# Entry of a mixture-of-experts stage: the first two tiles' tokens picked by matmul from split rows, the list of tiles made later

### What does this kernel compute?

```python
x = x + gnn(layernorm(x), src, dst, edge_type)             # [625, 512]
xn = layernorm(x)
router_logits = xn @ router_w.T                            # [625, 16]
top_vals, top_idx = jax.lax.top_k(router_logits, 2)
weights = softmax(top_vals)
combine = zeros((625, 16)).at[arange(625)[:, None], top_idx].set(weights)
for each expert e:                                         # F = 1024
    hid = silu(xn @ gate_w[e]) * (xn @ up_w[e])
    acc = acc + combine[:, e][:, None] * (hid @ down_w[e])
return x + acc
```

### What was edited?

- The second layer norm is applied on ScalarE instead of VectorE, twice: xn and its high part xn_hi; VectorE then makes xn_lo.
- `early_masks` finds from the logits, ahead of the top-2 search, which tokens take expert 0 and expert 1. Their one-hot matrices `early_hot` pick the rows of tiles 0 and 1 on TensorE from xn_hi and xn_lo (10 matmuls of 512 columns a tile, `pick_tokens`), which are copied to SBUF and turned by transposes.
- Shares have a DRAM tensor of their own and a gather of their own. The gather of tile 2's tokens waits for the token rows, not for the shares.
- The loads of up 0 are issued ahead of the token store. The products of the slot names (p_slots) come after gate 1, and `turn_hidden(0)` after them.
- FIXED is 4: the loads of tiles 0 to 3 and of gate and up 4 do not need the list, and the list is computed on VectorE in two pieces, ahead of body(2) and behind it. Further tiles of experts 0 to 3 stand at the end of the list.
- xs_hi, xs_lo, hs_hi, hs_lo and some small tensors get other places.

```diff
-FIXED = 1
+FIXED = 4
...
-                    v.tensor_scalar(xn[:, t], x2[:, t], meanvar[:, t, 0:1], rstd[:, t:t + 1],
-                                    ALU.subtract, ALU.mult).then_inc(ln2_ready, 1)
+                    v.tensor_scalar(shift[:, t:t + 1], meanvar[:, t, 0:1], -1.0, rstd[:, t:t + 1],
+                                    ALU.mult, ALU.mult).then_inc(scale2_ready, 1)
+
+                def token_lows(t):
+                    dve.wait_ge(ln2_ready, t + 1)
+                    dve.wait_ge(xn_hi_ready, t + 1)
+                    v.tensor_tensor(xn_lo[:, t], xn[:, t], xn_hi[:, t].bitcast(F32), ALU.subtract)
...
+                def normal2(t):
+
+                    act.wait_ge(scale2_ready, t + 1)
+                    s.activation(xn[:, t], x2[:, t], ACT.Identity, bias=shift[:, t:t + 1], scale=rstd[:, t:t + 1]).then_inc(ln2_ready, 1)
+                    s.activation(xn_hi[:, t], x2[:, t], ACT.Identity, bias=shift[:, t:t + 1], scale=rstd[:, t:t + 1]).then_inc(xn_hi_ready, 1)
...
                     pool.wait_ge(ln2_stored, 32)
+                    gather(2)
                     pool.wait_ge(shares_stored, 16)
-                    for e in range(1, 4):
-                        gather(e)
+                    gather_shares()
+                    pool.wait_ge(slots_ready, 1)
+                    for e in range(2):
+                        q.indirect_dma_start(early_share_rows[:, e], None, share_dram,
+                                             bass.IndirectOffsetOnAxis(ap=early_rows[:, e:e + 1].bitcast(U32), axis=0)
+                                             ).then_inc(early_shares_loaded, 16)
+                    gather(3)
+                    gather_shares()
...
+                    def early_masks():
+                        first_two = logits[:, :, 0:2].rearrange("p t e -> p e t")
+                        link("dve", dve, v.tensor_tensor(above[:], logits[:].unsqueeze(1).to_broadcast([TP, 2, T, NX]),
+                                                         first_two.unsqueeze(3).to_broadcast([TP, 2, T, NX]), ALU.is_gt))
+
+                        link("dve", dve, v.tensor_tensor(above[:, 1, :, 0], logits[:, :, 0], logits[:, :, 1], ALU.is_ge))
+                        link("dve", dve, v.tensor_reduce(n_above[:].rearrange("p t e -> p e t"), above[:], AX.X, ALU.add))
+                        v.tensor_scalar(early_mask[:], n_above[:], 2.0, None, ALU.is_lt).then_inc(early_mask_ready, 1)
+
+                    def early_hots():
+                        dve.wait_ge(early_rank_full, 1)
+                        dve.wait_ge(early_mask_ready, 1)
+                        link("dve", dve, v.scalar_tensor_tensor(early_place[:], p_early.rearrange("p (t e) -> p t e", t=T), 1.0, early_mask[:], ALU.add, ALU.mult))
+                        for e in range(2):
+                            for t in range(T):
+                                i = v.tensor_scalar(early_hot[e][:, t], slot_iota[:], 1.0, early_place[:, t, e:e + 1], ALU.add, ALU.is_equal)
+                            i.then_inc(early_hot_ready, 1)
...
-                    next_inputs(1)
+                    early_masks()
+                    choose(0)
+                    early_hots()
+                    choose(1)
+                    chosen()
+                    low("g", 0, 0)
+                    places()
+                    x_low(0)
+                    low("g", 0, 1)
+                    all_shares()
+                    low("u", 0, 0)
+                    low("u", 0, 1)
+                    x_low(1)
+                    low("g", 1, 0)
+                    slot_hots()
+                    low("g", 1, 1)
                     hidden(0)
                     low("u", 1, 0)
                     low("u", 1, 1)
...
-                    body(1, 1)
-                    with dve.Fori(2, AHEAD - 1) as e:
-                        body(e, None)
-                    body(AHEAD - 1, None)
+                    body(1)
+                    out_rows()
+                    list_groups()
+                    body(2)
+                    list_tiles()
+                    n = dve.value_load(later_tiles[:], min_val=0, max_val=MAXOV) + NX
+                    with dve.Fori(3, AHEAD - 1) as e:
+                        body(e)
+                    body(AHEAD - 1)
...
+                    def pick_tokens(e):
+
+                        pe.wait_ge(early_hot_ready, e + 1)
+                        for part in (xn_hi, xn_lo):
+                            for t in range(T):
+                                i = m.matmul(p_picked[e], early_hot[e][:, t], part[:, t], start=(part is xn_hi and t == 0),
+                                             stop=(part is xn_lo and t == T - 1))
+                        i.then_inc(picked_full, 1)
...
                     pe.wait_ge(xt_lo_ready, 1)
                     wide_product("g", 0, p_gate)
+                    turn_tokens(1)
                     wide_product("u", 0, p_up)
-                    turn_tokens(1)
-                    pe.wait_ge(shares_ready, 1)
-                    for t in range(T):
-                        i = m.matmul(p_shares, first_hot[:, t], shares[:, 0, t, 0:1], start=(t == 0), stop=(t == T - 1))
-                    i.then_inc(first_shares_full, 1)
-                    body(1, 1, False)
+                    pe.wait_ge(silu_ready, 2)
+                    pe.wait_ge(xt_lo_ready, 2)
+                    wide_product("g", 1, p_gate)
+                    pe.wait_ge(places_ready, 1)
+                    for c in range(2 * T):
+                        i = m.matmul(p_slots, slot_hot[:, c], tag[:, c].rearrange("p j e -> p (j e)"), start=(c == 0), stop=(c == 2 * T - 1))
+                    i.then_inc(slots_full, 1)
+                    turn_hidden(0)
+                    wide_product("u", 1, p_up)
+                    turn_tokens(2)
+                    pe.wait_ge(slots_ready, 1)
+                    down(0, True)
+                    body(2, None, False)
```

More of the change, by code:

```diff
@@ L87, in build @@
         xn = xn_whole[0:TP]
+        xt_hi_whole = sb("xt_hi_whole", [P, T * D], F32R)
+        xt_lo_whole = sb("xt_lo_whole", [P, T * D], F32R)
+        xn_hi, xn_lo = [a[0:TP].rearrange("p (t d) -> p t d", t=T) for a in (xt_hi_whole, xt_lo_whole)]
         logits = sb("logits", [TP, T, NX], F32)
@@ L157, in build @@
         with ExitStack() as g:
-            xt_hi = sb("xt_hi", [P, KC, N], F32R, g)
-            xt_lo = sb("xt_lo", [P, KC, N], F32R, g)
+            xt_hi, xt_lo = [a[:, 0:KC * N].rearrange("p (c n) -> p c n", c=KC) for a in (xt_hi_whole, xt_lo_whole)]
             w_nat = sb("w_nat", [P, 2, KC, D], F32, g)
@@ L932, in build @@
             gate_ahead = sb("gate_ahead", [P, 2 * F], F32, g)
-            hs_hi = sb("hs_hi", [P, FC, P], F32R, g)
-            hs_lo = sb("hs_lo", [P, FC, P], F32R, g)
+            hs_hi, hs_lo = [xt_hi_whole[:, i * F:(i + 1) * F].rearrange("p (c n) -> p c n", c=FC) for i in range(2)]
             y_sb = sb("y_sb", [P, D], F32, g)
+            early_tokens = [tokens[:], y_sb[:]]
             ahead = [a.rearrange("p (c f) -> p c f", f=F)
@@ L956, in build @@
             step = sb("step", [TP, 2, T], F32, g)
-            first_place = sb("first_place", [TP, T], F32, g)
-            first_hot = gate_ahead[0:TP, 0:T * P].rearrange("p (t n) -> p t n", t=T)
+            above = named
+            n_above = sb("n_above", [TP, T, 2], F32, g)
+            early_mask = sb("early_mask", [TP, T, 2], F16, g)
+            early_place = sb("early_place", [TP, T, 2], F32, g)
+            early_hot = [w_lo["d"][0:TP, 4 * e:4 * e + 2].rearrange("p c n -> p (c n)")[:, 0:T * P].rearrange("p (t n) -> p t n", t=T) for e in range(2)]
             weight = sb("weight", [TP, 2, T], F32, g)
@@ L987, in staged, with of_first @@
                 return ahead[i] if is_ahead(k, e) else half(stage[k], k, i)
+            def of_first(e):
+                return int(isinstance(e, int) and e == 0)
             def as_down(ap):
@@ L1145, in wide, with choose @@
                         return a.unsqueeze(2).to_broadcast([TP, T, NX])
-                    for c in range(2):
+                    def early_masks():
[13 more added lines that the diff above has]
+                            i.then_inc(early_hot_ready, 1)
+                    def choose(c):
                         src_logits = logits[:] if c == 0 else rest
@@ L1169, in _ @@
[L1169 to L1192, removed]
@@ L1193, in _ @@
-                    link("dve", dve, i)
-                    v.tensor_tensor(shares[:, 0], shares[:, 0], shares[:, 1], ALU.add).then_inc(shares_ready, 1)
-                    low("u", 0, 0)
-                    low("u", 0, 1)
-                    n_tok, n_extra, cum = rank[:, T], extra[:], upto
-                    v.memset(in_group[:, 0:FIXED], 1.0)
-                    link("dve", dve, v.tensor_scalar(n_extra, n_tok, float(P), None, ALU.is_gt))
-                    for k in range(2, T):
```

(118 more changed lines are left out.)

174 lines of the change are left out of this document (71 added, 103 removed).

### Where does the old version spend its time?

The page is one execution under the profiler, slowest core; times in us unless marked ns, Lnnn a source line. Parts: engine busy times, 40 slices in busy tenths (PEclk is TensorE's granted clock), DMA queues, the critical chain, the costliest instruction groups (busy, mean ns, idle before and its releaser), DMA issues. The chain is left out here.

```text
span 760.4 us, 11294 instructions
## 1 busy us (share of the span) xinstructions
PE 712.6 (94%) x3303; PEld 569.4 (75%) x3303; DVE 632.6 (83%) x1284; ACT 453.1 (60%) x636; POOL 265.0 (35%) x263
## 2 busy tenths in 40 slices
PE   5999999999999999999977759999999999999993
PEld 4777776777776777777756658888888888888883
DVE  8898878997899667667776989999999999988980
ACT  3433255553555555556444557888788887778861
POOL 3000077832777577777770010111111111111101
PEclk9999999999999999999975879999999999999998
DMA  7247488865888788887772799987979999999932
GB/s 212 102 131 246 140 276 291 278 207 168 286 255 268 248 287 283 270 282 227 205 219 69 268 360 356 350 299 273 372 267 366 368 384 382 372 384 375 386 107 28
DMA packets 50797, 202.44 MB, mean 266 GB/s; under 512 B 9143, under 2 KB 9268, under 8 KB 36292
## 3 DMA queue, kind: packets, MB, share of 16 engines
q1 hardware_dynamic: 31828, 143.36, 51.1%
q0 software_dynamic: 18928, 58.60, 27.0%
HBM read 174.13 MB, written 27.80 MB: 266 GB/s over the span
## 5 line engine op out<-in xcount | busy, mean ns | idle before, releaser
L356 POOL DMA_INDIRECT rows_sb<-h_dram,row_of x190 | 215.6, 1135 | 173.1 <-DVE row_of L498 86.7
L508 DVE TENSOR_TENSOR rows_lo<-rows_sb,rows_hi 128x512 fp32r<-128x512 f32 x190 | 130.0, 684 | 55.8 <-ACT rows_hi L628 55.2
L622 ACT COPY h_sb<-p_h 125x512 f32<-125x512 f32 x80 | 46.9, 587 | 149.8 <-PE p_h L734 149.7
L746 PE MATMUL p_h<-wt_hi_sb,xt_hi 128*125 128x512 f32 x320 | 128.5, 402 | 0.5 <-DVE xt_lo L432 0.5
L747 PE MATMUL p_h<-wt_lo_sb,xt_hi 128*125 128x512 f32 x320 | 126.8, 396 | 0.0
L748 PE MATMUL p_h<-wt_hi_sb,xt_lo 128*125 128x512 f32 x320 | 126.7, 396 | 0.0
L628 ACT CAST rows_hi<-rows_sb 128x512 fp32r<-128x512 f32 x190 | 108.1, 621 | 31.1 <-DMA rows_sb<-h_dram,row_of 26.4
L1088 POOL DMA_INDIRECT tokens<-token_dram,rows_of_tokens x16 | 15.8, 988 | 205.7 <-ACT rows_of_tokens L1300 164.1
L777 PE MATMUL p_sum<-rows_hi,seg_hot 128*125 128x512 f32 x190 | 80.1, 422 | 5.3 <-DVE rows_lo L508 5.0
L1120 DVE TENSOR_TENSOR g_lo_sb<-stage_gate,g_hi_sb 128x2048 fp32r<-128x2048 f32 x34 | 76.3, 2283 | 1.4 <-DVE later_tiles L1227 0.7
L778 PE MATMUL p_sum<-rows_lo,seg_hot 128*125 128x512 f32 x190 | 77.1, 406 | 0.0
(11 more groups left out here) (248 smaller groups left out, 1353.5 us busy)
## 6 DMA issues: line engine op xcount, KB each, us to landing
stage_up<-in_L_ffn_up_w SPq DMA_DIRECT2D x32, 1024.0 KB, 6.7
stage_gate<-in_L_ffn_gate_w SPq DMA_DIRECT2D x30, 1024.0 KB, 7.5
stage_down<-in_L_ffn_down_w SPq DMA_DIRECT2D x30, 1024.0 KB, 7.2
h_dram<-h_sb SPq DMA_DIRECT2D x80, 224.0 KB
w_nat<-in_L_gnn_W_rel SPq DMA_DIRECT2D x16, 1024.0 KB, 8.3
rows_sb<-h_dram,row_of POOLq DMA_INDIRECT x190, 4.7
h_dram<-h_sb SPq DMA_DIRECT2D x80, 26.0 KB
stage_gate<-in_L_ffn_down_w SPq DMA_DIRECT2D x2, 1024.0 KB, 8.3
```

The costliest lines, as they stand in the source:

```text
L356: q.indirect_dma_start(rows_sb[:, b % ROWS], None, h_dram[0:1 + made(n) * TP], bass.IndirectOffsetOnAxis(ap=row_of[:, b:b + 1].bitcast(U32 ...
L508: v.tensor_tensor(rows_lo[:, b % PARTS], rows_sb[:, b % ROWS], rows_hi[:, b % PARTS].bitcast(F32), ALU.subtract).then_inc(part_lo, 1)
L746: m.matmul(o, xt_hi[:, dc, at], wt_hi_sb[:, j % 2, dc], start=(dc == 0), stop=False)
```

### How fast was the old version?

| what | value |
|---|---|
| time, median of 3 runs (lowest, highest) | 764.09 us (760.64, 764.64) |
| the profiled execution's own time | 762.3 us |
| its span | 760.4 us |
| PE, DVE, ACT, POOL busy | 94%, 83%, 60%, 35% of the span |
| stage entered / first expert matmul / gate of tile 1 starts | 415.7 / 429.8 / 454.0 us |
| window 440 to 450: PE busy of 10 us, granted clock, DMA share | 3.44 us, 0.79, 0.99 |
| window 470 to 480: PE busy of 10 us, DVE busy, granted clock, DMA share | 10.00 us, 9.78 us, 1.00, 0.98 |
| window 490 to 500: PE busy of 10 us, DMA share | 10.00 us, 0.61 |
| window 540 to 740: PE busy of 200 us, DMA share | 200.00 us, 0.93 |
| PE on one tile at the full clock: gate, up, token turn, down, hidden turn | 5.57, 5.57, 0.44, 5.6, 0.87 us |
| DVE waits for xs_hi of the next tile, 460 to 740 | 19.2 us in 15 times |
| median from issue to landing: stage_gate, stage_up, stage_down half | 7.5, 6.7, 7.2 us |

### Did it help?

The edit cost 2.1% of the run time.

| | before | after |
|---|---|---|
| time, median (lowest, highest) of 10 runs each | 762.80 us (760.64, 765.02) | 779.16 us (775.57, 782.28) |
| profiled execution: time, span | 762.3, 760.4 us | 780.56, 778.7 us |
| a node tile of the graph layer's last part (three of the four steps from tile to tile) | 5.3 us | 6.8 us |
| expert stage entered (in the profiled execution) | 415.7 us | 423.0 us |
| list of tiles finished | 444.2 us | 499.8 us |

The change made the kernel 2.1% slower: the ratio is 1.0214, 95% interval 1.0191 to 1.0238.

A forecast was written before the change was run, and what follows sets the result against it. The prediction took VectorE, with almost no slack, to limit how much of gate 1's 12 us earlier start survives: about 4 us at gate 4, less 1 for DMA, a gain of 3 us, giving 761.0 us, range 756 to 767.

The forecast's parts named there:

- the list as 6.7 us of work in VectorE's order: List of tiles, before done while TensorE waited (437.5 to 444.2): now its 6.7 us stand between later tiles' low parts.
- spare little ahead of tile 0, about 429 instead of 429.8: Expert stage's entry: picks from split rows spare little; tile 0's first product at about 429 instead of 429.8.
- VectorE gives most of the lead back: Early tiles: gate 1 can start 12 us earlier, mostly given back on VectorE; gate 4 starts about 4 us earlier.
- The gather of tile 2, forecast to start near 449, land near 458 and cost part of one wait: Tile 2's gather starts only after gate 1, near 449, lands near 458, costing part of one TensorE wait for hidden rows.
- DMA takes another microsecond: Relief at 490 to 500 is lost as tile 4 no longer keeps expert 3's weights; costs a microsecond.
- the strongest way to the other side, 768 us by DMA: Load ahead pushes the halves behind it late by 5.5 us, over their slack; about 768 us. Slower overall: 0.17.
- The forecast took the earlier gate 4 for the end's gain: From gate 1 TensorE is never idle, so the end moves by what survives: 4 less 1, a gain of 3 us.

### Why was the prediction wrong?

Forecast were 761.0 us and a range of 756 to 767; it took 779.2 us, 2.1% more than before. Gate 4 below is the first gate matmul of tile 4, and so on.

- **The main cause, which the prediction did not have: the list of tiles came too late for the loops that need it.** The forecast counted the list as 6.7 us of work in VectorE's order and put at nothing what the other engines would wait for it. TensorE, ScalarE, SyncE and GpSimd read the number of tiles before they enter their loops over the later tiles. The change put the list's second piece behind tile 2's work on VectorE: it was finished at 499.8 us instead of 444.2. TensorE stood 6.5 us before tile 3. GpSimd was idle for 27 us, 23 of them with the output rows of tile 0 ready in y_sb (since 478.4), as the first scatter-add is inside its loop; the add took 9.76 us, ScalarE waited 8.0 us for it before it could split the next down weights, and gate 4 started at 525.4 instead of 509.1. With the list's second piece moved ahead of tile 2's work and nothing else changed, the kernel took 768.8 us, 10.3 less than with the whole change. With the first add alone moved out of the loop it took 775.3, 3.9 less.
- **The second cause, at the entry: the step "spare little ahead of tile 0, about 429 instead of 429.8" took the entry's start as given.** The layer norm on ScalarE is two passes of 0.8 us a tile (1.4 us from start to start) in front of the casts that the next node tile's messages wait for, and three of the four steps from node tile to node tile took 6.8 us instead of 5.3. With the norm back on VectorE and the high parts made where ScalarE was idle the kernel took 773.0 us, 6.2 less. Counted from the stage's entry the step itself held: less the 7.3 us of the later entry the first expert product started at 428.1. In the kernel before, ScalarE was only about half busy in that stretch (5.15 of 10 us between 390 and 400), but the place in its order is what counted: an operation put in front of what the next engine waits for costs its length each time. The Trainium skill (ScalarE: Activation LUTs, What ACT_TABLE_LOAD costs) has 186 ns + 0.833 ns an element for an activation, about 93 ns more for each scale or bias given by a pointer to a column, and an overlap of about 93 ns between two. For 512 elements with both that is an estimate of 0.80 us each and 0.71 from start to start. By that rule the trace agrees: 0.81, 0.80 and 0.72 us.
- **The step "VectorE gives most of the lead back" named the wrong bound for this kernel, though its count of VectorE's work held as far as it went.** Forecast was that VectorE's extra work would take back all but 4 us of a start 12 us earlier. The forecast followed VectorE's order of work and put the hidden products of tile 0 near 447 and those of tile 3 near 503.5 ("instead of 505", which is where they began in the kernel before; they ended at 506.6, so the forecast meant 3.1 us). In the kernel after, less the 7.3 us of the later entry, the first ended at 445.2 and TensorE had a lead of 3.4 us at gate 2; then VectorE sat idle for 2.7 and 9.9 us, and the products of tile 3 ended near 517. Following one engine's list of work gives its earliest times; it says nothing of a third engine's wait. With both faults undone (the list ahead of tile 2's work, the norm on VectorE) VectorE had no gap over 1.5 us up to gate 4, and gate 4 started 3.1 us earlier than before, where the forecast had about 4: without the two faults this step was right in kind and about right in size.
- **The gather of tile 2, forecast to start near 449, land near 458 and cost part of one wait, was right in time and a little short.** Less the 7.3 us it started at 450.5 and landed at 460.0. TensorE waited 4.6 us for it, and behind the wait the granted clock was 0.50 from 468 to 472 us, so that the token turn, down and hidden turn took 9.7 us instead of 6.9: TensorE lost 7.4 us of its lead there. What of this counts at gate 4 is not shown by a run: with both faults undone TensorE still waited 4.3 us for it, but VectorE, which had no gap, set gate 4 there. This gather took 9.5 us, where the median of the kernel's 15 was 6.9, and the first scatter-add, with the DMA share at 1.02 to 1.05 from 504 to 510 us, 9.8; each moves 256 KB. The Trainium skill (DMA: Bandwidth & Descriptors, Anatomy of one DMA — SWDGE (gpsimd) path) gives 2.0 us + bytes / 436,000; for 262,144 bytes that is an estimate of 2.6 us. The measurement decides: the add issued at 513.0, with the DMA share at 0.46 from 510 to 520 us, landed in 4.9 us, and the last one in 4.6. With few loads around it such an add took about half as long as among weight loads, and still nearly twice the estimate.
- **"DMA takes another microsecond", and the strongest way to the other side, 768 us by DMA.** The kernel before with only FIXED set to 4, which loads 6.3 MB of weights again, took 762.8 us (ratio 0.9976 to 1.0014): nothing. The transfers ran at a share of 1.02 from 490 to 520 us, and TensorE did not wait. With TensorE ahead of that kernel's pace a term appears, of uneven size: with both faults undone a half of gate 5's weights took 17.25 us to land, TensorE waited 1.5 us for the hidden rows, and gate 5 started 1.2 us ahead of the kernel before where gate 4 had been 3.1 ahead. With GpSimd's first add moved out of its loop as well, the lead fell only from 2.4 to 2.1 us. So the forecast 1 us was the right kind of term, measured once at 1.9 and once at 0.3, and small beside the two that were missing.
- What is left of the change without its two faults is no gain: 762.84 us over 10 runs against 763.05 (ratio 0.9979 to 1.0039). That gate 1 starts far earlier (446.8 us, or 439.5 less the later entry, against 454.0) bought nothing. In the trace of the whole change TensorE then waited 1.5 and 1.3 us for low parts of gate 1 and up 1 and 4.6 us for the gather, and lost 2.8 us by the lower clock. In the trace without the two faults 3.1 us were left at gate 4; the late half of gate 5's weights took 1.9, the slower matmuls up to the last tile 0.8, and the time from the last tile's gate to the end grew by 1.3, which makes the span 1.0 us longer than before. The forecast took the earlier gate 4 for the end's gain and did not have the last two. These sizes are read from one trace each, and no run takes one of them out. Why the matmuls take 5.60 us instead of 5.57 (their inputs lie in other places now) and why the end grew stays open; so does the 12.07 us that a half of up 1's weights took to land.

### What carries over to other kernels?

When a result is moved later "because nothing early needs it", list every engine that waits for it, also for a loop's bound, and look for work inside those loops that does not need it; an indirect transfer of ready data waited 23 us for a number that it did not use. An engine that is half idle is no free place for work: what counts is what stands behind the new operation in its order, and a cost of 1.4 us there came back in three of the four steps from node tile to node tile. A lead in the middle of a kernel is not yet a gain: follow it to the last instruction, as 3.1 us at gate 4 were less than nothing at the end. And when one engine's ledger says that a stage is bound by it, check the other engines' waits in the same order before the sum is believed.

### What did the runs show of the hardware?

- A 1 MB half of gate, up or down weights, each in its own buffer, landed in 6.7 to 8.7 us in the median in the kernels before and after. One half took 12.07 us (whole change, DMA share 1.00 from 443 to 455 us), and one each 16.46 us (list moved ahead alone) and 17.25 us (both faults undone, share 1.01 to 1.04 from 500 to 525), where other loads were issued just ahead of it. The span of issue to landing, not the share, shows the queue: the share stood at 1.01 to 1.02 from 600 to 720 us in both kernels with no wait at TensorE.
- Behind a wait of 4.6 us TensorE's granted clock was 0.50 (1.2 GHz) from 468 to 472 us and 1.00 again from 474; down matmuls took 0.43 us instead of 0.23. Behind the wait of 6.5 us for the list it was 0.50 again until 502, and the hidden turn took 1.97 us instead of 0.87.
- A scatter-add of 256 KB landed in 7.5 to 9.8 us from 535 to 740 us of the kernel after, where the DMA share was 1.02 (535 to 560), 0.91 (560 to 600) and 0.99 (700 to 740), and in 4.6 to 5.0 us where it was low: the add at 513.0 (0.46 from 510 to 520) and the last three (0.46 from 744 to 750, 0.25 from 761 to 766).
- With the loads of a tile no longer skipped, a core's transfers reached 425 GB/s over 10 us (the kernel before with only FIXED set to 4, 490 to 500 us), where the kernel before showed 174 in the same window and at most 387 in those of 10 us from 480 to 540.
- The gathers of 64-byte share rows occupied GpSimd for 2.87 us in the mean (9 of them between 540 and 700 us), the gathers of 2 KB token rows for 0.99 us. Other share gathers of the same kernel, at 504.7 and 524.0, took 0.96 and 0.95 us, so the row size alone does not explain it. They stood off the path here.
